# Context projections issued in two pieces, in consecutive slots of a cross-attention kernel

**Profile.** How to read it: one execution, slowest core, us unless ns; L and a number is a source line. 1 busy time by engine, 2 the same in 40 slices (tenths; PEclk the granted TensorE clock), 3 DMA queues, 4 the chain that set the end, 5 groups by cost and what they waited for, 6 DMA issues and landing times. The chain is left out here.

```text
span 2298.2 us, 57214 instructions
## 1 busy us (share of the span) xinstructions
PE 1767.4 (77%) x17680; PEld 1549.4 (67%) x17680; DVE 1670.5 (73%) x5322; ACT 1145.8 (50%) x2184; POOL 1519.9 (66%) x1522
## 2 busy tenths in 40 slices
PE   7568778787787777778777777787778788878776
PEld 3467666677676676667677666677767677767675
DVE  2068777877777777777777777777877877877887
ACT  2145554545445545554545555555555554455554
POOL 4767766667766667766667766666766766766754
PEclk9789998998899999998999999999999998899998
DMA  5577665667555667565667565576666566666552
GB/s 196 157 188 190 155 169 130 163 164 187 152 151 144 167 163 188 153 169 128 165 163 189 152 168 139 158 177 174 158 162 150 155 181 160 161 159 150 154 137 54
DMA packets 409552, 366.53 MB, mean 159 GB/s; under 512 B 17200, under 2 KB 380592, under 8 KB 405168
## 3 DMA queue, kind: packets, MB, share of 16 engines
q1 hardware_dynamic: 409520, 366.12, 61.6%
HBM read 216.63 MB, written 149.42 MB: 159 GB/s over the span
## 5 line engine op out<-in xcount | busy, mean ns | idle before, releaser
L438 POOL TENSOR_TENSOR p_all<-p_all,rl 128x924 f32<-128x924 f32 (+3 forms) x512 | 608.1, 1209 | 151.7 <-DVE rl L699 149.3
L558 ACT ACTIVATE p_all<-tr_ps 128x512 f32<-128x512 f32 x640 | 370.9, 597 | 502.1 <-PE tr_ps L848 501.5
L766 PE MATMUL job_ps<-c_hi,w_kv 128*128 128x176 f32 (+1 forms) x2560 | 577.3, 314 | 29.6 <-DVE rest L681 23.8
L407 POOL TENSOR_TENSOR parts<-rest,zero 128x512 bf16<-128x512 f32 (+1 forms) x192 | 199.4, 1039 | 560.0 <-DVE rest L681 559.9
L582 ACT ACTIVATE p_all<-p_all 128x512 f32<-128x512 f32 x640 | 401.2, 627 | 317.0 <-DVE p_all L668 316.7
L838 PE MATMUL s_ps<-k_all,q_all 128*128 128x128 bf16 x2560 | 263.1, 228 | 321.3 <-DVE p_all L668 318.6
L766 PEld LDWEIGHTS job_ps<-c_hi,w_kv 128*128 128x128 f32 x2560 | 463.0, 208 | 41.0 <-DVE rest L681 24.0
L648 DVE TENSOR_REDUCE m_seg<-s_ps 128x4 f32<-128x308 f32 (+1 forms) x1280 | 445.4, 390 | 34.8 <-PE s_ps L838 34.7
L664 DVE TENSOR_TENSOR p_all<-s_ps,m_seg 128x308 f32<-128x308 f32 (+1 forms) x1280 | 455.4, 398 | 0.1
L838 PEld LDWEIGHTS s_ps<-k_all,q_all 128*128 128x128 bf16 x2560 | 170.7, 105 | 422.2 <-DVE p_all L668 386.7
L681 DVE TENSOR_TENSOR rest<-job_ps,parts 128x512 f32<-128x512 f32 (+1 forms) x192 | 131.7, 687 | 443.8 <-ACT parts L530 424.0
(11 more groups left out here) (55 smaller groups left out, 2250.0 us busy)
## 6 DMA issues: line engine op xcount, KB each, us to landing
q_all<-q_scratch SPq DMA_DIRECT2D x64, 960.0 KB, 10.2
k_all<-k_scratch SPq DMA_DIRECT2D x64, 960.0 KB, 7.8
raw_in<-in_cT SPq DMA_DIRECT2D x32, 1024.0 KB, 5.0
raw_in<-in_xT SPq DMA_DIRECT2D x32, 768.0 KB, 12.6
q_scratch<-parts SPq DMA_DIRECT2D x64, 384.0 KB, 2.7
k_scratch<-parts SPq DMA_DIRECT2D x64, 384.0 KB, 3.9
x_res<-in_x SPq DMA_DIRECT2D x128, 160.0 KB, 2.3
out<-y SPq DMA_DIRECT2D x128, 160.0 KB, 1.8
```

The costliest lines, as they stand in the source:

```text
L407: pool.tensor_tensor(dst[:, 1, :], src, zero[0:r, :].broadcast_to((r, NB * S)), ALU.add)\
L438: pool.tensor_tensor(pr[:, h0:h1, a:e], pr[:, h0:h1, a:e], rl[:, h0:h1, s:s + 1].broadcast_to((P, n, e - a)), ALU.mult)
L558: act.activation(pT[:, j * QH:(j + 1) * QH, :], tr_ps[i % 2][:, :].rearrange("p (h s) -> p h s", h=QH), ACT.Copy).then_inc(tr_copied, 1)
L766: last = pe.matmul(dst, w[a], m[c], start=(i == 0 and (a, c) == PASSES[0]), stop=(stop and i == len(pairs) - 1 and (a, c) == PASSES[-1]))
```

**Timings so far.**

| what | value |
|---|---|
| median of 3 runs | 2298.57 us (2295.99 to 2300.45) |
| the profiled execution's own time | 2300.03 us |
| its span in the profile | 2298.2 us |
| mean granted TensorE clock | 0.923 |
| PE busy | 1767.4 us (77%) |
| DVE busy | 1670.5 us (73%) |
| POOL busy | 1519.9 us (66%) |
| ACT busy | 1145.8 us (50%) |
| DMA, one queue | 61.6% of 16 engines' span |

**Reference program.**

```python
q = heads(x @ to_q_w)
h_txt = sdpa(q, heads(ctx[:, :77] @ to_k_w), heads(ctx[:, :77] @ to_v_w))
...   # the same for rows 77:81, 81:85 and 85:128, each with its own weights
out = merge(h_txt) + merge(h_obj) + merge(h_oth) + merge(h_ip)
out = out @ to_out_w + to_out_b + x
```

**Change tried.** The three key jobs move from slots 0, 2, 4 to slots 1, 3, 5; the two others stay in slots 7 and 9. Each `kv` job is issued in two pieces: the 12 matmuls of the 77-row segment at the end of the slot before, the other 12 and the identity matmul in its own slot. The copy out, the subtraction and the split of the three key jobs come one slot later with them. No instruction that computes is added or taken away.

```diff
-JOB_AT = [12, 14, 16] + [0, 2, 4, 7, 9] + [10, 10, 11, 11]
+JOB_AT = [12, 14, 16] + [1, 3, 5, 7, 9] + [10, 10, 11, 11]
...
-            def job(g, n):
+            def job(g, n, half=None):
...
-                pe.wait_ge(job_freed, jobs_before(g, n) - 1)
-                if (kind, i) == ("kv", 4):
+                if half != 1:
+                    pe.wait_ge(job_freed, jobs_before(g, n) - 1)
+                if (kind, i) == ("kv", 4) and half != 1:
                     pe.wait_ge(v_head_copied, g + 1)
                 if kind == "kv":
-                    if i == 0:
+                    if i == 0 and half != 1:
                         pe.wait_ge(c_lo_made, (g + 1) * CK)
                     dst = ps[:, :].rearrange("p (b t) -> p b t", b=NB)
                     for l, s in enumerate(LARGE):
+                        if half == 1 - l:
+                            continue
                         a, e = WIDE[s]
                         passes(dst[:, :, a:e], [([w[:, l, k, i * P:(i + 1) * P] for w in w_kv],
                                                  [t[:, k, :, a:e] for t in (c_hi, c_lo)]) for k in range(CK)])
+                    if half == 0:
+                        return
...
                         for gg, n in jobs_at(g, slot):
-                            job(gg, n)
+                            job(gg, n, 1 if JOBS[n][0] == "kv" else None)
+                        for gg, n in jobs_at(g, slot + 1):
+                            if JOBS[n][0] == "kv":
+                                job(gg, n, 0)
```

**Estimate beforehand.** It took the x tile's transfer and PE bursts that DVE waits behind to bound slots 0 to 9; a 1.4 us loss against 1.1 us gain gave net +0.3 us in 31 groups, about 9 us: 2307 us, range 2245 to 2345.

**Outcome.** Faster: a run takes 1.2% less time than it did.

The changed kernel takes 2272.82 us (median of 4 runs, 2270.14 to 2273.35) against 2299.51 us before (4 runs, 2295.99 to 2302.23): a ratio of 0.9882, 95% interval 0.9865 to 0.9900, so 1.2% faster. The forecast was 2307 us, 0.3% slower.

What follows compares the result with a forecast made beforehand.

Steps and rivals of the forecast that it cites:

- the x tile bounds the early slots: Slot 3: ACT stops for the x tile, about 4.9 us per group; nothing in the change brings the tile earlier.
- shortening the first key job's wait gives nothing: Ahead of the x tile: shortening DVE's 4.26 us wait mostly lets ACT arrive earlier and wait longer; counted as nothing.
- what moving and halving the key jobs costs: Behind the x tile: second key job's copy moves to slot 4, DVE stops there with work owed; loss about 1.4 us.
- the third key job: PE keeps half a key job for after the values step, where its clock was granted at 0.53; no time given.
- the gain behind the tile: Behind the value jobs: DVE's score waits of 1.76 and 0.56 us; spreading gives back about half, 1.1 us per group.
- such a way to the other side: All 2.32 us of waits go, DVE hides half of 1.4 us: 1.6 us per group, about 2249 us; faster overall 0.41.

**Why the forecast of slightly slower was wrong.**

**The main cause.** The change gained because the two value jobs, made in halves over four slots, no longer make DVE wait behind PE. Before, DVE waited 3.49 us per group in slots 9 to 11, 1.1 us for scores behind the value jobs and 2.4 us for an output copy that ACT could make only after PE's late transposes; after the change it waits 0.17 us there. Against that stand 2.64 us more in slots 1 to 6 (7.10 to 9.74 us), so 0.7 us per group net; small waits and 0.3 us less DVE busy time bring the group from 68.73 to 67.88 us, 27 us over the kernel. With the value jobs halved and the key jobs left as they were, the kernel took 2215.41 us; with the key jobs moved and halved and the value jobs left whole, 2305.65 us.

**Right: the x tile bounds the early slots after the change, and shortening the first key job's wait gives nothing.** The forecast counted nothing for DVE's wait for the first key job, since ACT would only arrive earlier at its stop for the x tile. That wait fell from 4.5 us to 3.1 us in two pieces, and the wait for the tile took it all: ACT's wait grew from 5.05 to 7.68 us per group, and the time from the tile's issue to its copy stayed at 12.7 us. With the tile's load issued first the changed kernel took 2089.34 us.

**Right in kind, too small: what moving and halving the key jobs costs.** The second key job's copy fell behind ACT's stop for the tile, and DVE stopped one slot earlier with more work still to do. That was priced at 1.4 us per group; DVE's waits in slots 1 to 6 grew by 2.64 us. The forecast named the third key job, of which half now stands behind the values step on PE at a low clock, but put no price on it: that half takes 2.24 us at a clock of 0.71, against 1.47 us at full clock before, and DVE waits 1.24 us for its copy in slot 6. With the tile's copies one slot later, so that the second key job's copy stands ahead of the stop again, the changed kernel took 2112.72 us.

**The step that failed: the gain behind the tile.** The forecast added two waits for scores in one group, 1.76 and 0.56 us, and gave back half, 1.1 us. The measured term is 3.3 us. What it lacked is DVE's wait for the output copy in slot 11, 2.4 us per group. That wait carries the name of ACT, a half-idle engine, and was not followed one step back; there ACT waited 2.03 us for PE's transposes behind the value jobs, so it belonged to the same lateness of PE. The 1.1 us for the scores came out right by luck: the group that was read is one of the worst, the mean over 27 groups is 1.1 us and not 2.32 us, and all of it went and not half. With 3.3 us in place of 1.1 us, and 2.6 us in place of 1.4 us, the sum turns from +0.3 to -0.7 us per group.

**The sum treated the two parts as independent, and they are not.** Halving the value jobs is worth 83 us alone and 33 us on top of the moved and halved key jobs. These by themselves cost only 0.3% (2305.65 us), though they add 2.7 us of waiting in the early slots, because DVE then waits 2.6 us less for PE in slots 9 to 11: it comes there later, and PE's clock there is higher. The forecast named such a way to the other side (DVE hides part of its loss in later idle time, about 2249 us) and held it for the less likely; the measured time lies between the two.

**The clock's share is open.** The mean granted clock, 0.923 before and 0.926 after, does not settle it, for it moved by slots: in slots 7 and 8, where the first value job falls, it was 0.58 and 0.80 before and is 1.00 after the change, as it is with the value jobs alone halved. Of five kernels with whole value jobs, two had a low clock there (the kernel before, and the same with nothing changed but the x tile's load issued first), and DVE waited 3.49 and 3.46 us in slots 9 to 11; in the other three, all with moved key jobs, it was 1.00 and the waits were 0.86, 0.42 and 1.57 us, none of them for scores. But the length of a whole job counts at full clock too: with the load first and the key jobs moved and halved, halving the value jobs took the 1.57 us away, at 1.00 in both. How the 3.3 us divide between the two was not tried alone. The forecast counted the clock on the side of the cost only.

**A wait on the page is not its price.** ACT's 5 us per group for the tile cost the kernel before 0.7% in all: with the load first, and nothing else changed, it took 2282.68 us. DVE's wait for the first key job stayed beside it, 4.95 us per group. With the key jobs moved and halved as well, the kernel took 2090.49 us. The Trainium skill's page "Perfetto Trace Analysis", section "Identifying the Most-Contended Engine", tells one to optimize first the engine of highest occupancy, TensorE being judged by other measures than its busy share. Among the other engines that is DVE here (73%); the stop that held the changed kernel was on ACT, 51% busy. The same page of the Trainium skill, section "Optimization Strategy", also says to find what blocks the gaps on the engine that one works on. This case bears that out: in the changed kernel DVE waited 439.5 us for ACT's copies of key and query jobs, more than for anything else.

**Open.** Why halving the value jobs gives nothing once the tile is early and the key jobs are moved and halved (2090.49 and 2089.34 us): DVE's waits for the output copy move from slot 11 to slot 1 (1.57 and 0.86 us against 0 and 2.34 us), with nearly the same sum. With the value jobs halved the granted clock of slots 0 and 1 is lower, 0.61 and 0.87 against 0.97 and 0.99, and the first half of the first key job takes 2.82 us against 2.07 us; whether that is what takes the gain back was not tried alone.

**What to carry to other kernels.**

Follow a wait back until an engine is found that is busy, and book the wait there: a wait for a half-idle copy engine can be the tail of a burst on the matmul engine two steps away. Take the size of a wait from many groups; one group may show twice the mean. Look at the granted clock where the waits are: a mean over the span can stand still while it moves by slots. Two waits that meet on one engine do not add; price a change with the other bound in place and with it gone, since either alone may show little. Before jobs are moved, look at what each in-order engine will stop for in the slot where they land, and issue the load that a stop waits for ahead of loads that are needed later.

**What the runs showed that was not expected.**

- The same load of 768 KB landed 12.6 us after its issue behind two loads of 960 KB on the same queue, and 4.9 us when issued ahead of them, while those two were late by 0.9 and 0.3 us only.
- With the tile early, moving and halving the key jobs gave 192 us; with the tile in its old place the same edit lost 7 us.
- Two kernels at mean granted clocks of 0.981 and 0.949, PE busy for 1653.2 and 1707.8 us, took the same 2090 us: with the load first and the key jobs moved and halved, the first has its value jobs whole and the second halved.
- With the load first in both, halving the value jobs alone, the same matmuls in four slots and no longer in two, brought the granted clock of slots 7 and 8 from 0.80 and 0.68 to 1.00.
